# Attention with layer norm on one core: x block-transposed by VectorE and split by GpSimd, a reordered beginning and a shared end

## The edit

In the images after the first, x no longer goes through TensorE. It is loaded in tiles of 128 tokens, four DMAs a tile, so that each 32x32 block lies where VectorE's transpose by blocks of 32x32 leaves a tile with channels in partitions; GpSimd copies the high part into `xt` and subtracts for the low part. The `xt` items leave the sequence, and the numbers of background steps per unit are drawn anew. The beginning loads the first columns of wk and wq first, takes wv before the rest of wk and wq, keeps the raw and split weights in other places, so that the wv split no longer waits for the stores of wk, and builds the bias window with long rows and a GpSimd copy. In the end ScalarE and VectorE split the context in GpSimd's place, the final projections stand up to two units earlier, and the final bias is added ahead.

```diff
-FINAL_UNITS = [56, 56, 60, 60, 62, 62, 64, 64]
+FINAL_UNITS = [54, 54, 58, 58, 60, 60, 62, 62]
+FINAL_EVICT = [57, 57, 61, 61, 63, 63, 65, 66]
-LOAD_X = [22, 22, 25, 28]
+LOAD_X = [22, 24, 28, 32]
-SEQUENCE += [xt(0), xt(1)]
-for tile in range(NT - 2):
-    SEQUENCE += [value(tile), xt(tile + 2)]
-SEQUENCE += [value(NT - 2)] + pieces(4) + [value(NT - 1)] + pieces(5, (0, 1, 2))
+SEQUENCE += [value(tile) for tile in range(NT - 1)] + pieces(4) + [value(NT - 1)] + pieces(5, (0, 1, 2))
...
-    return 4 if u < 16 and u % 4 == 0 else 5
+    return 5 if u in (10, 14, 18, 22, 26, 34, 46, 48, 50, 52, 54) else 4
...
+X_UNITS = [u - 1 for u in VALUE_UNITS[:NT - 1]]
+X_UNITS += [X_UNITS[-1] + 1]
...
             def load_x(b, t):
-                sp.dma_start(x_nat[0:rows(t), t % SLOTS, :], x_t[b, t * TT:t * TT + rows(t), :]
-                             ).then_inc(x_in[t % SLOTS], 16)
+                n = x_rows(t)
+                blocks, m = -(-n // QUAD), min(QUAD, n)
+                for a in range(128 // QUAD):
+                    part = bass.AP(tensor=x.tensor, offset=x.offset + (b * S + XB * t) * D + QUAD * a,
+                                   ap=[[D, m], [128, KT], [QUAD * D, blocks], [1, QUAD]])
+                    sp.dma_start(x_nat[QUAD * a:QUAD * a + m, t % SLOTS, 0:KT * blocks * QUAD].rearrange(
+                        "p (k b c) -> p k b c", k=KT, b=blocks), part).then_inc(x_in[t % SLOTS], 16)
...
# VectorE, in unit X_UNITS[t] - 2
+            def turn_x(im, t):
+                n, width = X_TILES * im.b + t, KT * QUAD * -(-x_rows(t) // QUAD)
+                dve.wait_ge(x_in[t % SLOTS], 64 * (X_TILES // SLOTS * im.b + t // SLOTS + 1))
+                if n >= 2:
+                    dve.wait_ge(x_lo, n - 1)
+                nc.vector.transpose(out=x_turned[:, t % 2, 0:width], in_=x_nat[:, t % SLOTS, 0:width]).then_inc(x_turn, 1)
# GpSimd, in unit X_UNITS[t]
+                pool.wait_ge(x_turn, n + 1)
+                nc.gpsimd.tensor_copy(xt[:, 0, :, XB * t:XB * t + m], turned_x).then_inc(x_hi, 1)
+                pool.wait_ge(x_hi, n + 1)
+                nc.gpsimd.tensor_tensor(xt[:, 1, :, XB * t:XB * t + m], turned_x,
+                                        xt[:, 0, :, XB * t:XB * t + m].bitcast(F32), ALU.subtract).then_inc(x_lo, 1)
# TensorE, ahead of a value tile
-                        xt_ready(im, t)
+                        pe.wait_ge(x_lo, X_TILES * im.b + x_tiles_to(at + n))
# ScalarE, the beginning
-            act.wait_ge(wv_raw, 16)
-            act.wait_ge(wk_kept, 16 * 2 * PAIRS)
-            weight_hi(wv_sb[:, 0, :, :], raw_wv)
+            act.wait_ge(wv_raw, 16)
+            weight_hi("wv", wv_sb[:, 0, :, :], raw_wv)
+            act.wait_ge(columns_in, 48)
+            keep_piece(pro, 4, 0)
+            act.wait_ge(wk_raw, 16)
+            weight_hi("wk", wk_split[:, 0], raw_wk[:, :, 128:D])
# ScalarE and VectorE, the end
+            def final_split(im, t):
...
+                nc.scalar.activation(ctx_split[:, t % 2, 0, :, 0:m], ctx_sb[:, :, t * TT:t * TT + m], ACT.Copy
+                                     ).then_inc(final_hi, 1)
...
+                nc.vector.tensor_tensor(ctx_split[:, t % 2, 1, :, 0:m], src, ctx_split[:, t % 2, 0, :, 0:m].bitcast(F32),
+                                        ALU.subtract).then_inc(final_lo, 1)
```

More of the change, by code:

```diff
@@ L116, in place @@
         e = u - 2
-        ends[item] = min(e + (1 if used <= 2 or item[0] in ("xt", "out") else 2), UNITS - 1)
+        ends[item] = min(e + (1 if used <= 2 or item[0] == "out" else 2), UNITS - 1)
     assert max(at) < UNITS
@@ L122 @@
 STEPS, EVICT = place(SEQUENCE)
-XT_UNITS = [u for tile in range(NT) for u in STEPS for w in STEPS[u] if w[0] == xt(tile)]
+XB = 128
+X_BLOCKS = XB // QUAD
+X_TILES = -(-S // XB)
+VALUE_UNITS = [min(u for u in STEPS for w in STEPS[u] if w[0] == value(tile)) for tile in range(NT)]
+X_UNITS = [u - 1 for u in VALUE_UNITS[:NT - 1]]
+X_UNITS += [X_UNITS[-1] + 1]
+assert X_UNITS[0] > max(u for u in STEPS for w in STEPS[u] if w[0] == ("piece", PAIRS - 1, 3))
 BANK = {item: n % 2 for n, item in enumerate(SEQUENCE)}
@@ L142, in wanted @@
         return not first
-    if item[0] in ("xt", "value") or item[0] == "piece" and item[1] >= PAIRS:
+    if item[0] == "value" or item[0] == "piece" and item[1] >= PAIRS:
         return not last
@@ L163, in evicted @@
     if last:
-        items += [("final", t) for t in range(NT) if FINAL_UNITS[t] + 1 == u]
+        items += [("final", t) for t in range(NT) if FINAL_EVICT[t] == u]
     return items
@@ L181 @@
 class Image:
-    xt = "xt"
     def __init__(self, b, first=False, last=False):
@@ L224, in out_tiles, with finals @@
     def out_tiles(self, u):
-        return out_tiles(u, self.first, self.last) if u >= 0 else []
+        return [w for w in out_tiles(u, self.first, self.last) if w[0] == "out"] if u >= 0 else []
+    def finals(self, u):
+        return [w for w in out_tiles(u, self.first, self.last) if w[0] == "final"] if u >= 0 else []
 class Prologue:
     b, first, last = -1, True, False
-    xt = "first_xt"
     def use(self, item):
@@ L260, in rows, with x_rows, x_tiles_to @@
     return LAST if t == NT - 1 else TT
+def x_rows(t):
+    return min(XB, S - XB * t)
+def x_tiles_to(token):
+    return -(-token // XB)
 def value_rows(t):
@@ L358, in attention_layernorm @@
         wo_raw = sem("wo_raw")
-        w_hi = sem("w_hi")
-        w_lo = sem("w_lo")
+        hi_done = {w: sem(f"{w}_hi") for w in ("wk0", "wq0", "wk", "wq", "wv", "wo")}
+        lo_done = {w: sem(f"{w}_lo") for w in ("wk0", "wq0", "wk", "wq", "wv", "wo")}
         wk_kept = sem("wk_kept")
@@ L369, in attention_layernorm @@
         grid_kept = sem("grid_kept")
-        by_w_kept = sem("by_w_kept")
-        window_in = sem("window_in")
-        cleared = sem("cleared")
+        chunk_cleared = sem("chunk_cleared")
+        chunk_in = sem("chunk_in")
+        window_made = sem("window_made")
+        q_cleared = sem("q_cleared")
+        prob_cleared = sem("prob_cleared")
         pad_cleared = sem("pad_cleared")
@@ L394, in attention_layernorm @@
         bank_free = [sem(f"bank_free{i}") for i in range(BANKS)]
-        xt_hi_done = sem("xt_hi_done")
+        first_hi = sem("first_hi")
+        x_turn = sem("x_turn")
+        x_hi = sem("x_hi")
+        x_lo = sem("x_lo")
         first_x_in = [sem(f"first_x_in{t}") for t in range(NT)]
@@ L406, in attention_layernorm @@
         res_bias = sem("res_bias")
+        final_bias = sem("final_bias")
+        final_hi = sem("final_hi")
+        final_lo = sem("final_lo")
         stats_done = sem("stats_done")
@@ L448, in _ @@
                              ).then_inc(columns_in, 16)
-            sp.dma_start(raw_wv, wv.rearrange("(t p) n -> p t n", p=128)).then_inc(wv_raw, 16)
-            sp.dma_start(raw_wo, wo.rearrange("(t p) n -> p t n", p=128)).then_inc(wo_raw, 16)
             sp.wait_ge(grid_made, 5)
             sp.dma_start(bias_grid, grid).then_inc(grid_kept, 16)
[L454 to L461, removed]
-            sp.wait_ge(grid_kept, 16)
[L463 to L468, removed]
+            sp.wait_ge(chunk_cleared, 1)
+            sp.wait_ge(grid_kept, 16)
             for a in range(2):
@@ L476, in _, with keep_split @@
                     sp.dma_start(v_dram[b, r, HALF:SK, :], stage[0:SK - HALF, 0, :]).then_inc(v_padded, 16)
-            for dst, src in ((bo_all, bo), (gamma_all, gamma), (beta_all, beta)):
-                sp.dma_start(dst[:, :], src.rearrange("(a d) -> a d", a=1).broadcast_to([TT, D])
-                             ).then_inc(small_in, 16)
+            def keep_split(kind, first, rest, src, kept):
+                sp.wait_ge(lo_done[first], 1)
+                for part in range(2):
+                    sp.dma_start(w_split[0, :, kind, part, :, :], w_sb[:, kind, part, :, :].bitcast(F32)).then_inc(kept, 16)
+                sp.wait_ge(lo_done[rest], 1)
+                for p in range(1, PAIRS):
+                    for part in range(2):
+                        sp.dma_start(w_split[p, :, kind, part, :, :],
+                                     src[:, part, :, 128 * p - 128:128 * p].bitcast(F32)).then_inc(kept, 16)
+            keep_split(KEY, "wk0", "wk", wk_split, wk_kept)
+            sp.dma_start(raw_wo, by_rows(wo)).then_inc(wo_raw, 16)
             def keep_value(im, t):
@@ L520, in body @@
                             keep_value(pro, work[1])
+                    if u == -5:
+                        for dst, src in ((bo_all, bo), (gamma_all, gamma), (beta_all, beta)):
+                            sp.dma_start(dst[:, :], src.rearrange("(a d) -> a d", a=1).broadcast_to([TT, D])
+                                         ).then_inc(small_in, 16)
+                        keep_split(QUERY, "wq0", "wq", wq_split, wq_kept)
                     return
@@ L524, in body @@
                         keep_value(im, work[1])
-                for work in im.out_tiles(u - 4):
```

(163 more changed lines are left out.)

132 lines of the change are left out of this document (68 added, 64 removed).

## The computation

```python
x_seq = x.reshape(B, S, 512)                       # B = 16, S = 900, 8 heads of d_k = 64
q, k, v = proj(wq, bq), proj(wk, bk), proj(wv, bv) # x_seq @ w + b, by heads
scores = einsum('bhqd,bhkd->bhqk', q, k) / sqrt(d_k)
scores = scores + spatial_bias[:, 0][dist]         # dist = |dh| + |dw| of the two tokens
attn = softmax(scores)
ctx = einsum('bhqk,bhkd->bhqd', attn, v).reshape(B, S, 512)
resid = ctx @ wo + bo + x_seq
out = (resid - mean) * rsqrt(var + 1e-5) * gamma + beta
```

## The kernel as it stood

| what | before |
|---|---|
| time, median of 3 runs | 3302.53 us (3301.56 to 3307.05) |
| profiled execution | 3300.92 us, span 3299.0 us |
| TensorE busy | 3141.2 us, 95% |
| ScalarE busy | 2758.5 us, 84% |
| VectorE busy | 2608.9 us, 79% |
| GpSimd busy | 1413.7 us, 43% |
| HBM traffic | 78 GB/s over the span |

### One profiled run, no edit

How to read it: one execution, slowest core, us unless ns; L and a number is a source line. 1 busy time by engine, 2 the same in 40 slices (tenths; PEclk the granted TensorE clock), 3 DMA queues, 4 the chain that set the end, 5 groups by cost and what they waited for, 6 DMA issues and landing times. The chain is left out here.

```text
span 3299.0 us, 127110 instructions
## 1 busy us (share of the span) xinstructions
PE 3141.2 (95%) x52744; PEld 2127.7 (64%) x52744; DVE 2608.9 (79%) x5589; ACT 2758.5 (84%) x7015; POOL 1413.7 (43%) x3049
## 2 busy tenths in 40 slices
PE   2899999999999999999999999999999999999986
PEld 2566666666666666666666666666666666666654
DVE  2477978878797887979778797887979778797887
ACT  1698897988889898898988889898898988889784
POOL 0133536354262533526344262543526344262545
PEclk7999999999999999999999999999999999999999
DMA  5222322323223232322323223232322323223221
GB/s 159 62 78 72 96 72 73 99 61 96 83 78 90 68 95 70 95 71 73 99 60 95 83 79 90 66 93 73 96 70 74 99 60 96 84 78 90 66 74 27
DMA packets 317939, 267.44 MB, mean 81 GB/s; under 512 B 109913, under 2 KB 240985, under 8 KB 317361
## 3 DMA queue, kind: packets, MB, share of 16 engines
q1 hardware_dynamic: 172242, 130.32, 15.2%
q10 hardware_dynamic: 145120, 129.00, 13.3%
HBM read 193.73 MB, written 63.66 MB: 78 GB/s over the span
## 5 line engine op out<-in xcount | busy, mean ns | idle before, releaser
L939 DVE CUSTOM_DVE_ANT_0 prob<-s_ps,window 128x450 f32<-128x450 f32 x1920 | 1108.3, 613 | 458.9 <-PE s_ps L693 458.8
L809 ACT ACTIVATE prob<-prob,own 128x450 f32<-128x450 f32 x1920 | 1266.2, 663 | 161.0 <-DVE own L939 151.0
L825 ACT ACTIVATE prob<-prob,weight 128x450 f32<-128x450 f32 x1920 | 1173.3, 660 | 75.0 <-POOL weight L1052 75.0
L952 DVE STREAM_TRANSPOSE prob_t<-prob 128x960 f32<-128x960 f32 x960 | 1125.5, 1173 | 57.4 <-PE pv_ps L713 34.5
L713 PEld LDWEIGHTS pv_ps<-prob_t,values 64*64 64x64 f32 x30720 | 752.5, 133 | 379.3 <-issue 335.8
L693 PE MATMUL s_ps<-k_sb,q_sb 64*32 64x450 f32 x15360 | 845.9, 544 | 43.8 <-DVE own L939 42.1
L713 PE MATMUL pv_ps<-prob_t,values 64*64 64x120 f32 x30720 | 856.2, 260 | 26.3 <-ACT ctx_sb L835 24.2
L610 PE MATMUL r_ps<-xt,w_sb 128*128 128x450 f32 x3072 | 705.8, 377 | 9.0 <-ACT stage L783 3.9
L610 PEld LDWEIGHTS r_ps<-xt,w_sb 128*128 128x128 f32 x3072 | 562.1, 189 | 94.7 <-issue 29.4
L1038 POOL TENSOR_TENSOR lead<-own,other 128x4 f32<-128x4 f32 x480 | 112.1, 233 | 1017.2 <-DMA other<-own 1016.8
L1052 POOL TENSOR_TENSOR weight<-total,minus_one 128x4 f32<-128x4 f32 x480 | 503.0, 1048 | 37.7
(11 more groups left out here) (56 smaller groups left out, 1462.7 us busy)
## 6 DMA issues: line engine op xcount, KB each, us to landing
w_sb<-w_split ACTq DMA_DIRECT2D x126, 512.0 KB, 4.0
values<-v_dram ACTq DMA_DIRECT2D x256, 240.0 KB, 3.2
tokens<-in_x SPq DMA_DIRECT2D x214, 240.0 KB, 3.2
other<-own SPq DMA_DIRECT2D x1920, 1.0 KB, 2.2
out<-tokens SPq DMA_DIRECT2D x105, 240.0 KB, 2.7
v_dram<-stage SPq DMA_DIRECT2D x96, 240.0 KB, 2.8
v_dram<-stage SPq DMA_DIRECT2D x32, 180.0 KB, 2.4
tokens<-in_x SPq DMA_DIRECT2D x30, 120.0 KB, 3.4
```

The source lines that it names most:

```text
L809: nc.scalar.activation(prob[:, im.unit(u) % RING, head, 0:HALF], prob[:, im.unit(u) % RING, head, 0:HALF], ACT.Exp, scale=-1.0, bias=own[: ...
L825: nc.scalar.activation(prob[:, im.unit(u) % RING, head, 0:HALF], prob[:, im.unit(u) % RING, head, 0:HALF], ACT.Copy, scale=weight[:, s, c: ...
L939: nc.vector.tensor_tensor_reduce(prob[:, im.unit(u) % RING, head, 0:HALF], s_ps[:, u % 2, head, 0:HALF], window[:, w0:w0 + HALF // GRID, : ...
L952: nc.vector.transpose(out=prob_t[:, g % 2, v % PER_GROUP, :, :].rearrange("p h k -> p (h k)"), in_=prob[:, im.unit(u) % RING, :, :].rearra ...
```

## On the chip

Faster: a run takes 2.7% less time than it did.

| what | before | after |
|---|---|---|
| time, median | 3304.12 us | 3214.47 us |
| ratio of after to before, 95% interval | | 0.9734 (0.9723 to 0.9746) |
| span of the profiled execution | 3299.0 us | 3210.2 us |
| TensorE busy | 95% | 97% |
| ScalarE, VectorE, GpSimd busy | 84%, 79%, 43% | 85%, 81%, 50% |

The change made the kernel 90 us faster. The median of before is that of the runs made beside the change.

A forecast was written before the change was run, and what follows sets the result against it. TensorE was taken to bound the middle, so work leaving it there shortens the path. From 3302.5 us, 60 for the middle, 32 for the beginning and 6 for the end came off: 3204.5, predicted as 3204 us, range 3165 to 3255.

The forecast's parts named there:

- the beginning: Up to 120 us, TensorE busy 54 of it: the change was to take 32 us off.
- the middle: From 120 to 3180 us, TensorE busy 3003.9 of 3060: a gain of 60 us, after 15 us off for late exchanges.
- the end: Last 120 us, TensorE idle 37 of them: moving the split off GpSimd was to give an estimated 6 us.
- what held wv: Beginning: TensorE's 38.6 us wait for the split wv was put on the stores of wk; 32 us counted as gain.
- the transposes: Middle: the 480 transposes of x hold TensorE 74.7 us, and they all go.
- the short runs: Middle: x in 128-byte runs raises the DMA share from 0.29 to about 0.5; some exchanges land late, 15 us off the gain.
- The strongest rival: Short runs hold up every exchange behind them: about 14 us an image, 210 in all, about 3415 us; chance of slower 0.07.

## Looking back

### Why the prediction held in the sum and missed in its terms

The forecast was 3204 us, and 3214.47 was measured. The direction held, and so did the bound: TensorE set the middle, and taking work from it there shortened the path. But the gain of 90 us was not made up as forecast: the beginning gave 53 us instead of 32, the middle 33 instead of 60, the end at most 3 instead of 6. These are read from the starts of the scores in the traces before and after; the beginning is counted up to unit 10 of the first image, the tenth of its 60 blocks of scores after the first. That the sum came within 11 us is luck: one part was taken 21 us too low and the other two 30 too high, and these nearly cancel.

**The main cause of the gain is the beginning.** With the old way of x (loaded plainly, transposed on TensorE, split by ScalarE and VectorE) put back into the changed kernel, it was still 49 us faster than before (3249.16 against 3298.43 us). The largest part of that which one run shows alone lay in one DMA: the gather of the bias window, 61 rows of 30 runs of 120 bytes, started its 1830 runs over 29.7 us, from 38.0 to 67.7, and the stores of the split wq stood behind it in the queue, which ScalarE waited for before it split wv. Cutting only this gather in two, of 45 and 16 rows, in the kernel before made it 22 us faster, and its runs started within 2.9 us. The change builds the window from long rows instead. The Trainium skill ("DMA: Bandwidth & Descriptors", section "Why a DMA increments its semaphore by 16 and not by 1") says that a DMA runs on the largest number of engines up to 16 that divides the slowest dimension of both its sides; by that rule 61 rows would get 1 engine, 45 rows 15 and 16 rows 16. The trace agrees with that rule in time, 29.7 against 2.9 us; its records do not name the engines.

**Step that failed: what held wv.** The prediction took TensorE's 38.6 us wait for the split wv as the price of the stores of wk, and counted 32 of it. In the trace before, those stores had landed by 38.4 us, and the split of wv began at 76.1: ScalarE had waited 36.1 us for the stores of wq, which the gather held up. With the gather in two TensorE's wait for wv was 13.9 us. With wv again split behind the stores of wk, and without the gather, the changed kernel waited 11.5 us for it and was 12 us slower. The change has no wait for wv at all. From the two traces, the 52.8 us that it has gained by unit 10 of the first image add up so: 8.5 us because the first scores start at 31.6 us instead of 40.1; 38.6 us of the wait for wv; 3.0 us of four waits for ScalarE's copies of the values; and 2.6 us because TensorE is busy 47.2 us instead of 49.8 for the same 312 matmuls. The last is the clock: while TensorE waited for wv its granted clock fell to the lower of its two levels, 1.2 of 2.4 GHz (0.50 of full between 45 and 85 us), and the first twelve value matmuls took 5.44 us, the next twelve, back at full clock, 3.04. Only the wait for wv was tried by runs; the other three are read from the traces.

**Term that was mis-sized: the transposes.** The prediction took the 74.7 us that TensorE was busy with the 480 transposes of x as their cost. Making all of them twice in the kernel before cost 49 us (43 to 54). A transpose's busy time reaches into that of the next matmul; four of them are busy 0.63 us, and the next group starts after 0.39. The row of the trace had the better number beside it, 50.0 us of weight loads for the same instructions. The Trainium skill ("Trainium Kernel Development and Optimization", section "Performance Expectations") says that matmul busy time is a bad measure of how close a kernel is to its limit, because matmuls are pipelined, and names the busy share of the weight loads among the good ones. Here the trace and the run agree: 74.7 us by matmuls, 50.0 by weight loads, 49 measured.

**Term that was mis-sized: the short runs.** The prediction allowed 15 us for x in runs of 128 bytes, by way of a mean packet of 47 ns and a DMA share of 0.5. With the same loads in whole rows of 2 KB, which leaves x in the wrong place and so prices the loads alone, the changed kernel was 24 us faster (3186.3 us, a ratio to before of 0.9661 against 0.9734), and one DMA a tile instead of four made no further difference (3188.73 us). The way to the number was wrong too. In the trace records the 216,000 packets of 128 bytes take 13.3 ns on average (those of 512 bytes 30, those of 2 KB 116), and the share rose from 0.29 to 0.33 only. The traces put the cost in the moment rather than in the share: a load takes 3.1 us to land instead of 2.2, and loads hold SyncE's queue ahead of the exchanges of statistics, of which the 480 went out 175 us in all after their data were ready, against 70 with whole rows. GpSimd, which waits for those, comes late to the split of x. TensorE waited 15.7 us for that split, and not at all with whole rows. Issue on SyncE takes 0.64 us for one of these DMAs against 0.42 in whole rows (medians from the trace); how much of the 24 us is this and how much is transfer was not separated by a run.

So the middle adds up: 49 us of transposes, 6.5 us of waits ahead of them for ScalarE's eviction of q that went with them, less 22 to 25 us for the short runs (from unit 10 to the last scores in the two traces with whole rows), is about 31 to 34, against 33 measured. The redrawn numbers of background steps were put back only together with the old way of x, so a part of their own is not shown.

**The end.** Last scores to end of span shrank from 58.2 to 55.3 us. Runs with the old end showed 56.2 and 56.4, runs with the new one 55.3 to 56.5. No gain of the new end is shown. The forecast's 6 us had no row under them that prices the move: TensorE's wait for the split context was 3.3 us while GpSimd made it, and is 3.4 us for VectorE's.

**The strongest rival**, exchanges held up so far that the kernel ends near 3415 us, named the mechanism that the traces show, at a ninth of the size: 24 us instead of 210.

### What to carry to other kernels

Size the removal of matmuls by the distance from start to start, or by the weight-load row, not by their busy time: here 47 and 50 us against 74.7, with 49 measured. When an engine waits for a store, look at what stands ahead of that store in its queue: here a small DMA, 214 KB in 61 rows of short runs, was the larger part of the wait. Before cutting a load into short runs, ask which latency-bound transfers share its queue, since the share of the DMA engines does not show their lateness.

### What the runs showed of the hardware beyond what was expected

The 214 KB gather of 61 rows moved at 7 to 8 GB/s, and the issue of the next eight DMAs on its queue took 35.21 us, against 11.51 behind the same gather in two parts. VectorE's block transpose of a 128x512 tile took 0.67 us, GpSimd's copy 0.61 and its subtraction 1.28 us (medians of the trace after), so neither engine became the bound; GpSimd's busy share rose from 43% to 50%.
